# Two short reversed sums per pair, taken against a PSUM bank, for one long one taken against a border tile

### Which function is being tuned?

```python
delta = jax.nn.softplus(delta @ dt_proj_w.T + dt_proj_b)
...
dA = jnp.einsum('bld,dn->bldn', dt, A)
dB_u = jnp.einsum('bld,bld,bln->bldn', dt, u, B)
dA_shift = jnp.pad(dA[:, 1:], ((0, 0), (0, 1), (0, 0), (0, 0)))
dA_cum = jnp.exp(jnp.flip(jnp.cumsum(jnp.flip(dA_shift, 1), 1), 1))
xs = jnp.cumsum(dB_u * dA_cum, 1) / (dA_cum + 1e-12)
y = jnp.einsum('bldn,bln->bld', xs, C)
```

### What was edited?

The sums of a pair become two scans, one for each chunk, with the running sum set by `max(sum + dt, raw)`, where `raw` is the input of the softplus, read from its `side` bank; since softplus(raw) is above raw and the sum is never below its last term, the maximum changes nothing. The tile of ones with a zero at the border goes. The bank of a `dt` slot is freed by the scan and no longer by the softplus; a new semaphore tells of the softplus.

```diff
@@ GpSimd
             def dtu_of_pair(at, s):
                 d, i = int(TABLE[s][0][-1]), TABLE[s][1]
+                pool.wait_ge(dt_done, 2 * at.pair(s))
+                pool.tensor_tensor(dtu[d][:], dt[d][:], u[d][:, i - 1:i + 1, PAD:], ALU.mult).then_inc(dtu_done, 1)
+
+            def cut_chunks(at, s):
+                d = int(TABLE[s][0][-1])
                 for j in (s - 1, s):
                     pool.wait_ge(side_free[at.bank(j)], at.freed(j))
-                pool.tensor_tensor(dtu[d][:], dt[d][:], u[d][:, i - 1:i + 1, PAD:], ALU.mult).then_inc(dtu_done, 1)
-
-            def cut_chunks(at, s):
-                d = int(TABLE[s][0][-1])
-                pool.wait_ge(rsum_done, at.pair(s))
                 pool.wait_ge(dtu_done, at.pair(s))
@@ ScalarE
-                        act.activation(dt[d][:, 0], side[:, at.bank(s - 1)], ACT.Softplus).then_inc(
-                            side_free[at.bank(s - 1)], 1)
-                        act.activation(dt[d][:, 1], src, ACT.Softplus).then_inc(free, 1)
+                        act.activation(dt[d][:, 0], side[:, at.bank(s - 1)], ACT.Softplus).then_inc(dt_done, 1)
+                        act.activation(dt[d][:, 1], src, ACT.Softplus).then_inc(dt_done, 1)
@@ ScalarE, guard
-                    act.wait_ge(rsum_done, b * (NDIR * PAIRS) + (gi // N + 1))
+                    act.wait_ge(cut_done, b * (NDIR * PAIRS) + (gi // N + 1))
@@ VectorE
-                        for j in (s - 1, s):
-                            dve.wait_ge(side_free[at.bank(j)], at.freed(j))
-                        sums, steps_ = halves(rsum[d]), halves(dt[d])
-                        last = 2 * L - 1
-                        dve.memset(sums[:, last:] if d == 0 else sums[:, 0:1], 0.0)
-                        out, data, turn = (sums[:, 0:last], steps_[:, 1:], border[:]) if d == 0 else (
-                            sums[:, 1:], steps_[:, 0:last], border[:])
-                        if d == 0:
-                            out, data, turn = out[:, ::-1], data[:, ::-1], turn[:, ::-1]
-                        dve.tensor_tensor_scan(out, data, turn, 0.0, ALU.add, ALU.mult).then_inc(rsum_done, 1)
+                        dve.memset(rsum[d][:, :, L - 1:L] if d == 0 else rsum[d][:, :, 0:1], 0.0)
+                        for h, j in enumerate((s - 1, s)):
+                            dve.wait_ge(dt_done, 2 * at.pair(s) - 1 + h)
+                            sums, steps_, raw = rsum[d][:, h], dt[d][:, h], side[:, at.bank(j)]
+                            if d == 0:
+                                out, data, least = sums[:, 0:L - 1][:, ::-1], steps_[:, 1:][:, ::-1], raw[:, 1:][:, ::-1]
+                            else:
+                                out, data, least = sums[:, 1:], steps_[:, 0:L - 1], raw[:, 0:L - 1]
+
+                            dve.tensor_tensor_scan(out, data, least, 0.0, ALU.add, ALU.max).then_inc(
+                                side_free[at.bank(j)], 1)
```

More of the change, by code:

```diff
@@ L333, in sequence_stage @@
         v_own = sb("v_own", [P, 4, 2, L])
-        border = sb("border", [P, 2 * L - 1])
         row_t = sb("row_t", [P, S])
@@ L356, in sequence_stage @@
         half_done = sem("half_done")
-        rsum_done, dtu_done, cut_done = sem("rsum_done"), sem("dtu_done"), sem("cut_done")
+        dt_done, dtu_done, cut_done = sem("dt_done"), sem("dtu_done"), sem("cut_done")
         e_done, f_done, g_done, scan_done, z_done = (
@@ L612, in dtu_of_pair @@
                 d, i = int(TABLE[s][0][-1]), TABLE[s][1]
-                for j in (s - 1, s):
-                    pool.wait_ge(side_free[at.bank(j)], at.freed(j))
+                pool.wait_ge(dt_done, 2 * at.pair(s))
                 pool.tensor_tensor(dtu[d][:], dt[d][:], u[d][:, i - 1:i + 1, PAD:], ALU.mult).then_inc(dtu_done, 1)
@@ L619, in cut_chunks @@
                 d = int(TABLE[s][0][-1])
-                pool.wait_ge(rsum_done, at.pair(s))
+                for j in (s - 1, s):
+                    pool.wait_ge(side_free[at.bank(j)], at.freed(j))
                 pool.wait_ge(dtu_done, at.pair(s))
@@ L834, in _ @@
             dve.memset(cut, CUT)
-            dve.memset(border[:, 0:L - 1], 1.0)
-            dve.memset(border[:, L - 1:L], 0.0)
-            dve.memset(border[:, L:], 1.0)
             dve.memset(slope[:, 0], -0.5)
```

### What does the profiler show before the change?

The page is one execution under the profiler, slowest core; times in us unless marked ns, Lnnn a source line. Parts: engine busy times, 40 slices in busy tenths (PEclk is TensorE's granted clock), DMA queues, the critical chain, the costliest instruction groups (busy, mean ns, idle before and its releaser), DMA issues. The chain is left out here.

```text
span 5925.6 us, 50719 instructions
## 1 busy us (share of the span) xinstructions
PE 5018.5 (85%) x14640; PEld 2540.6 (43%) x14640; DVE 4725.9 (80%) x4047; ACT 4088.8 (69%) x6429; POOL 4474.3 (76%) x2136
## 2 busy tenths in 40 slices
PE   6888888888888888888797878787979797999999
PEld 2333333333333334334343434343434344556578
DVE  6998989998999999989898999999999992222235
ACT  4878788888787888878787878787878784111100
POOL 4999999999999899989898989998999992000000
PEclk9999899999999999989898989898989898999999
DMA  2444444444434343434443434443434442343346
GB/s 83 130 130 128 125 128 129 132 129 131 124 125 134 125 129 130 128 121 131 122 132 124 129 125 126 133 125 121 131 126 132 128 131 91 95 139 113 103 164 217
DMA packets 555605, 755.30 MB, mean 127 GB/s; under 512 B 124091, under 2 KB 272443, under 8 KB 553277
## 3 DMA queue, kind: packets, MB, share of 16 engines
q1 hardware_dynamic: 540765, 737.36, 39.9%
q10 hardware_dynamic: 14560, 14.68, 0.8%
HBM read 662.04 MB, written 89.82 MB: 127 GB/s over the span
## 5 line engine op out<-in xcount | busy, mean ns | idle before, releaser
L633 POOL TENSOR_TENSOR g_ring<-dtu,b_ring 128x1024 f32<-128x1024 f32 x1026 | 2512.2, 2453 | 362.8 <-DVE e_ps L985 330.3
L985 DVE TENSOR_TENSOR_SCAN e_ps<-e_ps,g_ring 128x1024 f32<-128x1024 f32 x1024 | 2345.0, 2290 | 171.1 <-ACT e_ps L784 157.6
L784 ACT ACTIVATE e_ps<-dt,a_neg 128x512 f32<-128x512 f32 x2050 | 1398.4, 682 | 707.1 <-DVE v_own L1007 470.9
L1141 PE MATMUL y_ps<-v_ring,ident 128*128 128x512 f32 x3088 | 1621.2, 634 | 245.1 <-DVE res_gate L968 200.0
L642 POOL TENSOR_TENSOR v_ring<-z_ring,c_ring 128x1024 f32<-128x1024 f32 x768 | 1825.1, 2377 | 0.0
L794 ACT ACTIVATE f_ring<-rsum,consts,a_neg_half 128x512 f32<-128x512 f32 x2050 | 1645.8, 803 | 0.8
L998 DVE SCALAR_TENSOR_TENSOR z_ring<-f_ring,e_ps 128x1024 f32<-128x1024 f32 x768 | 934.8, 1217 | 48.6 <-issue 0.9
L1141 PEld LDWEIGHTS y_ps<-v_ring,ident 128*128 128x128 f32 x3088 | 588.2, 204 | 889.2 <-issue 809.2
L1141 PE MATMUL y_ps<-v_own,ident 128*128 128x512 f32 x1028 | 535.2, 616 | 0.0
L1074 PE MATMUL side<-u,conv_diag 128*128 128x512 f32 x1088 | 493.7, 597 | 25.3 <-ACT disp_ring L745 18.6
L1311 ACT ACTIVATE x_act<-x_ps,x_bg 128x512 f32<-128x512 f32 x128 | 87.9, 687 | 570.8 <-PE x_ps L1370 570.8
(11 more groups left out here) (135 smaller groups left out, 5165.1 us busy)
## 6 DMA issues: line engine op xcount, KB each, us to landing
b_ring<-bc_scr SPq DMA_DIRECT2D x1027, 256.0 KB, 3.7
c_ring<-bc_scr SPq DMA_DIRECT2D x1025, 256.0 KB, 3.4
pT_scr<-rowT_ring SPq DMA_DIRECT2D x136, 256.0 KB, 4.0
m_pT<-pT_scr SPq DMA_DIRECT2D x16, 2048.0 KB, 8.8
sT_scr<-sT_ring SPq DMA_DIRECT2D x272, 64.0 KB, 2.9
x_xT<-sT_scr SPq DMA_DIRECT2D x16, 1024.0 KB, 9.3
eo_scr<-x_eo SPq DMA_DIRECT2D x32, 512.0 KB, 5.1
m_eo<-eo_scr ACTq DMA_DIRECT2D x14, 1024.0 KB, 7.4
```

Of the source, the lines that this page charges most:

```text
L633: pool.tensor_tensor(g_ring[:, k], dtu[d][:], both(b_ring[:, k:k + 1]), ALU.mult).then_inc(g_done, 1)
L784: act.activation(e_ps[:, i % 2, h], dt[d][:, h], ACT.Exp, scale=a_neg[:, d, c, n:n + 1]).then_inc(e_done, 1)
L985: dve.tensor_tensor_scan(e, e, g, 0.0, ALU.mult, ALU.add).then_inc(scan_done, 1)
L1141: pe.matmul(y_ps[:, t % 2], ident[:], v, start=(t % (TILES // PAIRS) < 2), stop=True, skip_group_check=True).then_inc(v_used, 1)
```

### What were the times without the change?

| what | before |
|---|---|
| median of 3 runs | 5924.44 us (5920.06 to 5930.22) |
| the profiled execution, its time | 5927.52 us |
| the profiled execution, its span | 5925.6 us |
| busy TensorE / VectorE / ScalarE / GpSimd | 85% / 80% / 69% / 76% |
| the same in one 303 us stretch of the main loop (1027 to 1330 us) | 255.11 / 277.60 / 249.81 / 285.01 us |
| one decay (512 elements) on ScalarE, mean | 682 ns |
| one guard (512 elements) on ScalarE, mean | 803 ns |
| one guarded product (1024 elements) on VectorE, mean | 1217 ns |
| GpSimd's product with the B row, mean | 2453 ns |
| granted clock of TensorE | 0.933 |

### Faster or slower?

Change in run time: +2.5%.

The changed kernel takes 6078.43 us (median of 4 runs, 6077.31 to 6080.82), the kernel before 5927.33 us beside it (4 runs, 5920.06 to 5955.66): 1.0248 times as long, 95% interval 1.0221 to 1.0275. It is slower by 2.5%, and the forecast was 0.5% faster. The profiled execution spans 6079.0 us.

A forecast was written before the change was run, and what follows sets the result against it. VectorE, busy 277.6 of 303 us in the main loop, was taken as the path, its gaps mostly waits for ScalarE's decays. 5924 - 70 - 32 + 80 was written as 5882, with part of 0 to 30 us 5895; range 5850 to 5945.

The forecast's parts named there:

- about 70 us for the long sums: Main loop, VectorE: two scans against PSUM avoid nine long sums, 9 x 6.6 us, plus 0.7 us per other first sum.
- 32 us for GpSimd: GpSimd's products beside the sums: four times 2 us per sequence, mostly slack, 2 us of 8 counted, 32 us.
- the 0.7 us: First sums of a sequence that aren't long: each 0.7 us cheaper, 3.07 us against about 2.35 for two scans.
- a contest of VectorE and GpSimd for SBUF: Main loop sums: slow from a quarrel with GpSimd over SBUF; 3899 ns in the mean, against 2290 with a PSUM operand.
- The price of the late release: Bank freed by the scan instead of the softplus: later fills delay VectorE's next scan, 5 us a sequence, 80 us.
- the pair followed by the projections: Two fills wait for the sum, ending near 1097 us; VectorE's next scan slips from 1095.4 to about 1098.5, 3 us lost.
- the two followed by slots: The two pairs whose next fills are slots: the same reckoning gives losses of 1.4 and 0.6 us.
- the up to 30 left for waits further on: TensorE, 85% busy, catches up slowly after late fills: 0 to 30 us left for waits further on.
- The strongest case against itself: GpSimd's relief worth nothing, late fills also delay convolutions and column maxima, 4 us more a sequence: 5985 us; slower had 0.21.

### Why was the prediction wrong?

**The main cause.** Freeing the PSUM bank by VectorE's scan instead of by ScalarE's softplus costs 203 us: 6078.43 us with it, 5875.19 us with the same kind of scans and the bank freed by the softplus (there against another PSUM operand, which gives wrong sums for the same work). About half of it, 104 us, is TensorE's clock, which falls to 1.2 GHz of 2.4 while TensorE waits for the bank: kept busy by products of zeros during these waits, it keeps its clock and the changed kernel takes 5974.68 us. The other half, 99 us, is what is left of the late release at the full clock: the wait for the bank itself, passed on from TensorE to ScalarE, which works in order and owes a decay behind the copy of the late fill, and from there to VectorE. VectorE's idle time ahead of its main scan follows the three times: 178.8 us with the bank freed by the softplus, 287.7 us with the late release and TensorE kept busy, 373.7 us in the changed kernel.

**The gain of the scans, forecast at about 70 us for the long sums and 32 us for GpSimd.** The first is nearly right in size, the second was worth nothing that the runs show: the scans without the late release save 65 us, and a sequence then takes 298.4 us, as one of the kernel before whose first sum was short, 3.07 us instead of 9.88 (297.4). VectorE's busy time falls by 93 us and GpSimd's by 106 in the changed kernel, but except for the long sums it was time that the loop could spare. Nor did the 0.7 us show that the forecast counted for each short first sum, as two scans take 2.35 us and not 3.07.

**Why the old sum was slow.** The forecast blamed a contest of VectorE and GpSimd for SBUF, and the traces bear it out. While one long sum ran from 713.59 us for 9.88 us in the kernel before, GpSimd's instructions followed each other at their usual length:

```profile
714.54 2.34 POOL L642 TENSOR_TENSOR v_ring<-z_ring,c_ring 128x1024 f32<-128x1024 f32 x1
...
716.84 2.17 POOL L615 TENSOR_TENSOR dtu<-dt,u 128x1024 f32<-128x1024 f32 x1
...
718.98 2.35 POOL L633 TENSOR_TENSOR g_ring<-dtu,b_ring 128x1024 f32<-128x1024 f32 x1
```

The sum ended at 723.47 us, 2.14 us after the last of them, and a sum with nothing in its way takes 2.28 us; elsewhere it was GpSimd's product that stretched, to 4.21 us, beside a sum of 2.28. These times are, to 0.2 us, what comes out if one of the two waits for the rest of the other's instruction; the long sum let three of GpSimd's pass in a row. The Trainium skill ("SBUF — State Buffer", section "Who interferes with whom") says the same of a VectorE instruction with two SBUF inputs beside a GpSimd instruction that reads SBUF, and that one with at most one SBUF input, outside VectorE's 2-port modes, doesn't contend; the traces agree, with 1202 ns in the mean for each scan that takes its second operand from PSUM.

**The price of the late release, forecast at 5 us a sequence, 80 us in all.** This is the step that failed. Its mechanism was right: the two projection fills that used to begin before the sum had to wait for it, ScalarE stood at their copies, and VectorE's next scan slipped. The size was wrong, since the fills were given their old durations. In the kernel before they came 0.82, 1.52 and 1.11 us after other work of TensorE; now they come after 6.77, 4.13 and 7.07 us of waiting, at 0.69, 0.50 and 0.50 of the clock, and take 5.30 instead of 3.70 us and 3.78 instead of 2.05. From the start of a sum to VectorE's next main scan the forecast reckoned 6.4 us for the pair followed by the projections, and for the two followed by slots 4.9 and 4.8 us (losses of 1.4 and 0.6 us on the 3.49 and 4.19 us of the kernel before); the changed kernel shows 7.81, 6.51 and 6.51. With TensorE kept busy by products of zeros these are 6.22, 4.78 and 4.78: at the full clock the reckoning held to 0.2 us. The total agrees: without the clock's 104 us the late release cost 99, which is the 80 forecast and 19 of the up to 30 left for waits further on. The Trainium skill ("TensorE: Matmul & The Clock Gate", Part 1) puts it as a gate that passes half the pulses, 1.2 GHz of 2.4, when the array has been idle and all of them when it has been busy; the granted clock of these stretches agrees.

**The strongest case against itself** that the forecast gave was 5985 us, with GpSimd's shorter products worth nothing, which came true, and late fills that delay convolutions and column maxima by 4 us more a sequence, which did not (its own terms add up to 5924 - 70 + 80 + 64 = 5998 us for this case): VectorE's waits for the column maxima grew only from 61.4 to 73.4 us in the whole run, and those for the convolutions from 73.5 to 77.3. The extra cost came from the clock, which the forecast had not reckoned with at all, although it reckoned when the fills would begin, and so how long TensorE would stand.

**The sum.** Forecast: 70 + 32 us of gain against 80 us of price, and up to 30 us for waits further on. It was also added up wrongly: 5924 - 70 - 32 + 80 is 5902 us, where the forecast wrote 5882 and then 5895 with part of the 30. The slip of 20 us is small beside the price that was missed, but the terms as they stood gave hardly any gain. Measured: 65 us of gain against 203 us of price, 104 of it the clock's. The difference of the two measured numbers, 138 us, is what the change costs against a kernel before of 5940.10 us; beside its own runs (5927.33 us) it is 151.

### What carries over to other kernels?

When an instruction takes an operand from a buffer that others are waiting to refill, its own time is only half of the account: the buffer's release moves to its end, and the price is read from who refills the buffer next and which engine, working in order, waits behind that refill. If the one made to wait is TensorE, price its next work at half the clock, unless it has something else to do meanwhile; giving it products of zeros in a wait took 104 us off here. In this kernel the fills behind waits of 4.13 and 7.07 us ran at 0.50 of the clock and the one behind 6.77 us at 0.69; where they came 0.82 to 1.52 us after other work, they ran at 1.00. An operand moved to PSUM to keep VectorE clear of GpSimd is a gain when the reading does not decide when a bank comes free for a waiting engine (65 us here, in a run that priced it with an operand that gives wrong sums).

### What did the runs show of the hardware that was not expected?

After a wait of only 4.13 us TensorE ran its next fill at 0.50 of the clock, 1.2 GHz, for all its 3.78 us. Putting 18 products with zeros a sequence into such waits made the changed kernel 1.7% faster (5974.68 us against 6078.43).

Scans that fight GpSimd for SBUF don't lose less by being shorter: with the operand in SBUF and the scans split in two, a scan of 511 elements, 1.2 us by itself, took 2986 ns in the mean, and the two together more than the one of 1023 elements (383.1 us of busy time in all against 253.4):

```profile
L923 DVE TENSOR_TENSOR_SCAN rsum<-dt,ones 128x511 f32<-128x511 f32 x130 | 383.1, 2986 | 4.0 <-ACT dt L717 4.0
```
